# Expert 0's first two chunks in uncut float32, and a new order of the stages ahead of the experts

## The edit

Chunks 0 and 1 of expert 0 (`is_lean`) take tokens, raw weights and gated tiles in float32, one product for three; their low and high halves (`h` stages, and the tokens' low halves) are left out. Chunk 2 and all other experts stay cut, so expert 0's cut weights are still made, but are first needed by chunk 2. The load of expert 2's raw weights, which overwrites expert 0's, waits for the two float32 down products. The three lists are reordered; the transposed attention weights go to bank 6 in place of bank 3, and the last transposes of tokens (`row_bank`) to bank 4.

```diff
+LEAN = 2
...
+        Tf = at([2, HK, WMAX], start=0)
         Hhl = at([2, 2, HK, WMAX], F16, start=0)
-        Hh, Hl = Hhl[:, 0], Hhl[:, 1]
+        Hh, Hl = Hhl[:, :, 0], Hhl[:, :, 1]
...
-        xh0c, xl0c = [at([EK, WMAX], F16)], [at([EK, WMAX], F16)]
+        lean = [at([EK, WMAX], start=4 * MK * WMAX)]
+        xh0c, xl0c = [at([EK, WMAX], F16, start=4 * MK * WMAX)], [at([EK, WMAX], F16)]
...
+            if c < LEAN:
+                lean.append(at([EK, CW], start=(EK * (COLS + CW * (c - 1)))))
+            xh0c.append(at([EK, CW], F16, start=(EK * (COLS + CW * (c - 1)))))
...
-        PE_ORDER = """F20 T00 T01 F210 Q00 F211 Q01 F212 S00 Q02 S01 T10 Q03 S02 T11 S03 q10 A0 k10 V00 v10 q11 k11 V01 v11
+        PE_ORDER = """F20 T00 T01 F210 Q00 F211 Q01 F212 S00 Q02 S01 T10 Q03 S02 T11 S03 q10 k10 A0 v10 V00 q11 k11 V01 v11
                    S10 q12 k12 O00 V02 v12 S11 T20 q13 k13 O01 V03 v13 S12 T21 O02 S13 O03 A1 q20 k20 V10 v20 q21 k21 v21
-                   S20 q22 k22 V11 v22 S21 q23 G00 k23 G01 V12 M0 v23 O10 S22 O11 S23 V13 X00 O12 X01 H00 H01 O13 A2 H02
-                   V20 H03 D00 V21 D01 G10 D02 G11 O20 V22 M1 X10 V23 X11 O21 H10 O22 H11 O23 H12 H13 G20 D10 G21 D11 M2
-                   D12 X20 X21""".split()
+                   S20 q22 k22 V11 v22 S21 q23 G00 k23 G01 S22 V12 M0 v23 S23 O10 O11 V13 X00 X01 A2 O12 V20 H00 O13 V21
+                   H01 H02 V22 H03 O20 D00 V23 D01 G10 O21 G11 O22 M1 O23 D02 X10 X11 H10 H11 H12 G20 H13 G21 M2 D10 D11
+                   X20 X21 D12""".split()
         ACT_ORDER = """F2 W1 U0 U1 U2 B0 T00 T01 q00 v00 U3 q01 v01 E0 B1 q02 v02 T10 q03 v03 T11 L0 q10 A0 v10 B2 q11 P00
-                    v11 q12 P01 v12 T20 q13 I00 P02 v13 T21 I01 P03 L1 A1 q20 v20 q21 v21 q22 N0 P10 G00 G01 q23 v22 P11 K0
-                    v23 X0 P12 X00 L2 X01 H00 h00 P13 H01 A2 h01 H02 h02 H03 h03 N1 G10 P20 G11 P21 K1 X1 X10 X11 P22 H10
-                    h10 P23 H11 h11 H12 h12 H13 h13 I10 I11 N2 G20 G21 K2 X2 X20 X21""".split()
-        DVE_ORDER = """F10 A0 F11 B0 F20 C0 A1 W1 F21 W0 T00 T01 U1 U2 Q00 B1 C1 Q01 A2 E0 B2 Q02 C2 T10 Q03 T11 U3 L0 Q10
-                    R00 Q11 P00 R01 Q12 P01 R02 T20 Q13 P02 R03 T21 P03 L1 O0 N0 Q20 Z0 Q21 R10 Q22 P10 R11 J00 Q23 P11 G0
-                    R12 J01 P12 X00 L2 X01 J02 J03 R13 H00 P13 h00 H01 J04 h01 O1 H02 N1 h02 Z1 H03 J05 h03 R20 R21 P20 G1
-                    P21 R22 X10 X11 P22 R23 H10 P23 h10 H11 O2 h11 N2 H12 h12 Z2 H13 J10 h13 J11 J12 G2 J13 X20 J14 X21
-                    J15""".split()
+                    v11 q12 P01 v12 T20 q13 P02 v13 T21 P03 L1 A1 q20 v20 q21 v21 q22 N0 P10 G00 q23 G01 P11 v22 K0
+                    v23 X0 L2 P12 X00 X01 A2 H00 P13 H01 P20 H02 I00 H03 P21 I01 N1 G10 P22 G11 P23 K1 X1 X10 X11
+                    H10 I10 H11 N2 H12 I11 G20 H13 G21 K2 X2 X20 X21""".split()
+        DVE_ORDER = """F10 A0 F11 B0 F20 C0 A1 W1 F21 W0 T00 T01 U1 U2 Q00 B1 C1 Q01 A2 E0 B2 Q02 C2 T10 Q03 T11 L0 U3 Q10
+                    R00 Q11 P00 R01 Q12 P01 R02 T20 Q13 P02 R03 T21 P03 L1 O0 N0 Q20 Z0 Q21 R10 Q22 R11 P10 Q23 P11 G0
+                    R12 L2 P12 R13 P13 H00 R20 O1 N1 H01 P20 R21 H02 Z1 H03 R22 P21 P22 R23 P23 G1 J00 O2 N2 Z2 H10 J01
+                    J02 H11 J03 J04 H12 J05 J10 H13 J11 J12 G2 J13 X20 J14 X21 J15""".split()
...
+        def is_lean(e, c):
+
+            return isinstance(e, int) and e == 0 and c < LEAN
+
+        def halves(n):
+
+            return n - LEAN * HK
+
+        def token_halves(n):
+
+            return n - LEAN * EK
...
-            return bank[3][0:2 * HEADS, :].bitcast(F16)
+            return bank[6][0:2 * HEADS, :].bitcast(F16)
+
+        def row_bank(c, k):
+
+            return bank[4 if (c, k) == (NCH - 1, 1) else 7]
...
+                if isinstance(e, int) and e == RAW:
+                    sp.wait_ge(dn_mm, LEAN)
                 sp.wait_ge(ew_lo, (e - 1) * 6)
...
-                    A.activation(xh[0][c][:, m, :], bank[7][:, 0:w], ACT.Copy, scale=SXS).then_inc(xs_hi, 1)
+                    A.activation(lean[c][:, m, 0:w] if c < LEAN else xh[0][c][:, m, :], row_bank(c, m)[:, 0:w], ACT.Copy,
+                                 scale=1.0 if c < LEAN else SXS).then_inc(xs_hi, 1)
...
-                if not static or n >= 2:
-                    dve.wait_ge(h_lo, n - 1)
-                V.scalar_tensor_tensor(out=Tt[:, m % 2, 0:w], in0=hidden_bank(static, e, i, 1)[:, 0:w],
-                                       scalar=ST_ / (SXS * SW), in1=sg[:, m % 2, 0:w], op0=ALU.mult,
-                                       op1=ALU.mult).then_inc(t_ready, 1)
+                if not static or n >= LEAN * HK + 2:
+                    dve.wait_ge(h_lo, halves(n - 1))
+                V.scalar_tensor_tensor(out=Tf[:, c, m, 0:w] if is_lean(e, c) else Tt[:, m % 2, 0:w],
+                                       in0=hidden_bank(static, e, i, 1)[:, 0:w],
+                                       scalar=ST_ * SW if is_lean(e, c) else ST_ / (SXS * SW), in1=sg[:, m % 2, 0:w],
+                                       op0=ALU.mult, op1=ALU.mult).then_inc(t_ready, 1)
...
-                pe.wait_ge(h_lo, (j + 1) * HK)
-                pe.wait_ge(h_hi, (j + 1) * HK)
-                if c == 0:
+                if is_lean(e, c):
+                    pe.wait_ge(t_ready, (j + 1) * HK)
+                else:
+                    pe.wait_ge(h_lo, halves((j + 1) * HK))
+                    pe.wait_ge(h_hi, halves((j + 1) * HK))
+                if (LEAN if static and e == 0 else 0) == c:
                     pe.wait_ge(ew_lo, (e + 1) * 6)
...
+                    if is_lean(e, c):
+                        for m in range(HK):
+                            ins = mm(sums(TPC * c + i), Tf[:, c, m, a:a + P], w2_of(wst, par, m),
+                                     start=m == 0 and TPC * c + i in FIRST_IN_BANK, stop=False, skip_group_check=True)
+                        continue
                     ins = cut_products(sums(TPC * c + i),
...
+                        if is_lean(e, c):
+                            mm(dst[:, 1], zero16[:], zero16[:, 0:NSP], start=False, stop=False, skip_group_check=True)
+                            for m in range(HK):
+                                ins = mm(dst[:, 0], w2_of(wst, par, m)[:, k * P:(k + 1) * P], Tf[:, c, m, 0:NSP],
+                                         start=False, stop=False, skip_group_check=True)
+                            continue
...
-                    if c == 0:
-                        pe.wait_ge(ew_lo, e * 6 + 4)
-                    pe.wait_ge(xs_lo, e * (NCH * EK) + EK * (c + 1))
+                    if is_lean(e, c):
+                        pe.wait_ge(ew_in[0], 32)
+                        pe.wait_ge(xs_hi, EK * (c + 1))
+                    else:
+                        if (LEAN if static and e == 0 else 0) == c:
+                            pe.wait_ge(ew_lo, e * 6 + 4)
+                        pe.wait_ge(xs_lo, token_halves(e * (NCH * EK) + EK * (c + 1)))
                     if static and j == 0:
 
                         pe.wait_ge(v_read, MK * NCH)
-                        pe.wait_ge(logit_sub, NCH)
+                        pe.wait_ge(attn_T_ready, NCH)
...
+                    if is_lean(e, c):
+                        for k in range(EK):
+                            ins = mm(hidden_bank(static, e, i, which)[:, 0:w], w13_of(wst, par, which, k, m),
+                                     lean[c][:, k, 0:w], start=k == 0, stop=k == EK - 1)
+                        ins.then_inc(done, 1)
+                        continue
                     cut_products(hidden_bank(static, e, i, which)[:, 0:w],
...
                 elif stage[0] == "A":
                     if c == 0:
                         pe.wait_ge(k16_dma, 32)
-                        pe.wait_ge(tok_read, slots_until(1))
-                    else:
-                        pe.wait_ge(u_ready, MK * c)
+                    pe.wait_ge(logit_sub, c + 1)
                     pe.wait_ge(attn_ready, c + 1)
...
                     pe.wait_ge(attn_T_ready, c + 1)
                     if n == 0:
+                        pe.wait_ge(tok_read, slots_until(1))
                         for m in range(MK):
                             ins = spread(bank[4][:, m * NSP:(m + 1) * NSP], NSP)
                         ins.then_inc(spec_mm, 1)
                         m = 0
-                    if m:
+                    if n:
                         pe.wait_ge(u_ready, n)
                     spread(bank[3][:, 0:w], w).then_inc(aB_mm, 1)
...
-                    bank7_free(stage)
+                    if row_bank(c, m) is bank[7]:
+                        bank7_free(stage)
+                    else:
+                        pe.wait_ge(wo_read, SLOTS)
...
-                    bank7_free(stage)
+                    if row_bank(c, m) is bank[7]:
+                        bank7_free(stage)
+                    else:
+                        pe.wait_ge(y2T_ready, EK * NCH)
```

(34 more changed lines are left out.)

## The computation

```python
h = tok(x)                                       # patches @ W + b, class token, positions, layernorm
h = concatenate([cls_tok, h], axis=1)            # 32 images x 38 tokens x 256
h = h + attn(layernorm(h))                       # q, k, v: 256 -> 512; scan over the tokens; 512 -> 256; layernorm
xt = layernorm(h).reshape(-1, 256)
scores = softmax(xt @ wg)                        # 8 experts
top_scores, sel = top_k(scores.T, 1024)
routed = xt[sel] * top_scores[..., None]
g = silu(einsum('ecd,edh->ech', routed, w1)) * einsum('ecd,edh->ech', routed, w3)   # 256 -> 512
out = h + zeros.at[sel].add(einsum('ech,ehd->ecd', g, w2))                          # 512 -> 256
```

## The kernel as it stood

| what | before |
|---|---|
| median of 3 runs | 469.42 us (469.12 to 470.12) |
| the profiled execution's own time | 472.23 us |
| its span | 470.4 us |
| TensorE busy (PE) | 417.5 us (89%), 3026 products |
| VectorE busy (DVE) | 314.5 us (67%) |
| ScalarE busy (ACT) | 192.7 us (41%) |
| GpSimd busy (POOL) | 95.9 us (20%) |

### Its profile

One profiled execution on the slowest core, in us unless ns is written; L12 is line 12 of the kernel. 1 busy time (PEld: TensorE's weight loads), 2 busy tenths in 40 slices (PEclk: granted clock), 3 DMA queues, 4 the chain that ended last, 5 costly groups with the idle time before them and its releaser, 6 DMA issues.

```text
span 470.4 us, 8113 instructions
## 1 busy us (share of the span) xinstructions
PE 417.5 (89%) x3026; PEld 284.7 (61%) x3026; DVE 314.5 (67%) x668; ACT 192.7 (41%) x376; POOL 95.9 (20%) x100
## 2 busy tenths in 40 slices
PE   6979898997588477688988999999999999999995
PEld 5847466574364254355655776676776676776664
DVE  4977688887856735997696684674674675663353
ACT  5548366563344353423242433433433433433321
POOL 1153110300200200504047051251241241200000
PEclk9979889987876977999999999999999999999998
DMA  8900330000000002200334005004004000000001
GB/s 280 382 2 2 135 133 1 1 1 0 1 0 2 0 0 71 119 1 2 108 141 175 1 2 185 1 0 185 0 0 184 0 0 0 2 2 0 1 35 73
DMA packets 7742, 26.24 MB, mean 56 GB/s; under 512 B 2030, under 2 KB 2510, under 8 KB 6558
## 3 DMA queue, kind: packets, MB, share of 16 engines
q1 hardware_dynamic: 7678, 25.82, 14.9%
q0 software_dynamic: 32, 0.00, 0.0%
HBM read 24.50 MB, written 1.32 MB: 55 GB/s over the span
## 4 chain that ended last, share of the span: by engine, by line
PE 70%; DVE 19%; ACT 4%; issue 4%; DMA 1%; SPq 1%; POOL 0%; DVEq 0%; ACTq 0%
PE bank L1233 21%; PE bank L1234 21%; PE bank L1235 21%; DVE front L1024 2%; DVE front_weights L1031 2%; DVE front L826 2%; DVE stats L834 2%; DMA front<-xT 1%; PE bank L1457 1%; PE bank L1524 1%; PE bank L1515 1%; ACT wh L805 1%; DVE wl L826 1%; ACT front_weights L688 1%; PE bank L1431 1%
## 5 line engine op out<-in xcount | busy, mean ns | idle before, releaser
L1024 DVE SCALAR_TENSOR_TENSOR front<-bank,front 128x384 f32<-128x384 f32 (+1 forms) x96 | 53.3, 555 | 80.1 <-PE bank L1235 79.2
L688 ACT ACTIVATE front_weights<-front 128x384 f16<-128x384 f32 (+1 forms) x96 | 50.2, 523 | 118.7 <-DVE front L1024 118.7
L1233 PE MATMUL bank<-front,wh 128*128 128x386 f16 (+1 forms) x256 | 84.7, 331 | 6.2 <-DVE front L1024 2.6
L1233 PE MATMUL bank<-wh,front_weights 128*128 128x256 f16 x288 | 80.2, 278 | 6.7 <-DVE front_weights L1031 5.4
L1234 PE MATMUL bank<-front,wh 128*128 128x386 f16 (+1 forms) x256 | 84.7, 331 | 0.0
L1235 PE MATMUL bank<-front,wl 128*128 128x386 f16 (+1 forms) x256 | 84.3, 329 | 0.0
L1234 PE MATMUL bank<-wl,front_weights 128*128 128x256 f16 x288 | 80.1, 278 | 0.0
L1235 PE MATMUL bank<-wh,front_weights 128*128 128x256 f16 x288 | 80.1, 278 | 0.0
L1031 DVE TENSOR_TENSOR front_weights<-front,front_weights 128x384 f16<-128x384 f32 (+1 forms) x96 | 64.2, 669 | 20.4 <-ACT front_weights L688 19.6
L678 ACT ACTIVATE front<-bank 128x384 f32<-128x384 f32 (+1 forms) x96 | 46.0, 479 | 77.5 <-PE bank L1235 77.3
L610 POOL TENSOR_TENSOR odd_chunk<-y2T,front 128x384 f32<-128x384 f32 (+1 forms) x42 | 49.0, 1200 | 105.4 <-DMA front<-raw_rows_sp 36.6
(11 more groups left out here) (206 smaller groups left out, 668.2 us busy)
## 6 DMA issues: line engine op xcount, KB each, us to landing
wst<-w SPq DMA_DIRECT2D x8, 1024.0 KB, 5.0
wst<-w SPq DMA_DIRECT2D x8, 512.0 KB, 5.8
front<-score_rows SPq DMA_DIRECT2D x6, 576.0 KB, 6.3
front<-xT SPq DMA_DIRECT2D x4, 576.0 KB, 8.7
wst<-wqkv SPq DMA_DIRECT2D x1, 1536.0 KB, 13.7
front<-xT SPq DMA_DIRECT2D x3, 384.0 KB, 5.2
out_patch<-front SPq DMA_DIRECT2D x3, 384.0 KB, 2.4
wst<-tok_w SPq DMA_DIRECT2D x3, 256.0 KB, 4.7
```

The costliest lines, as they stand in the source:

```text
L688: A.activation(Hh[:, (par + c) % 2, m, 0:w], Tt[:, m % 2, 0:w], ACT.Copy).then_inc(h_hi, 1)
L1024: V.scalar_tensor_tensor(out=Tt[:, m % 2, 0:w], in0=hidden_bank(static, e, i, 1)[:, 0:w], scalar=ST_ / (SXS * SW), in1=sg[:, m % 2, 0:w], ...
L1233: mm(out, ah, bh, start=start and i == 0, stop=False, skip_group_check=free)
```

## Forecast, written ahead of the run

The prediction took the last chunk's attention chain ahead of the search as the bound: statistics some 12 us earlier, less 2 to 4 us of tail growth, left about 9 us, so 460 us, range 451 to 469.

## Timing with the edit

The kernel after takes 450.48 us (median of 4 runs, 448.76 to 450.81); the kernel before, beside it, 469.27 us.

The account below looks back on a forecast made before the run.

Parts of the forecast that it names:

- What sets the end: Ahead of the search, the last chunk's chain (attention transpose, scan, projection, norms, gate) sets the end; a shift there reaches it.
- The attention transpose of the last chunk 8 to 10 us earlier: On TensorE, chunk 2's transpose, put ahead of expert 0's first hidden tiles, was to come 8 to 10 us earlier.
- The price of VectorE's halves: Ahead of the search, twelve VectorE operations (8 low halves, 4 token halves), about 6.7 us, were to go.
- the lead at the projection's statistics: In the last chunk's chain, the projection's statistics were to come some 12 us earlier.
- Float32 at four times a float16 product: On TensorE, float32 products at two to four times the price: at most 8 us more in all at full clock.
- The tail 2 to 4 us longer by the float32 tiles in it: The 26 us tail behind the statistics, with three float32 hidden tiles ahead of the last transposes, was to grow 2 to 4 us.
- The other way, 473 us by float32 tiles queuing at the lower clock: Float32 tiles queue in TensorE ahead of the chain's small products, 16 us more, about 473 us; slower was given 0.14.

## Afterwards

### Why the prediction missed

**What sets the end: right.** The prediction took the last chunk's chain (attention transpose, scan, projection, norms, gate) for the path, and everything behind the search's start to follow. Expert 0's chunk 2, with which the search starts, came 19.8 us earlier (160.78 after 180.62 us) and the kernel 18.8 us.

**The attention transpose of the last chunk 8 to 10 us earlier: the term that failed first.** The prediction took that for putting it ahead of expert 0's first hidden tiles. It came 15.0 us earlier (102.97 after 118.00 us), 5 to 7 us more. What stood ahead of it before was already 10.4 us: TensorE waited 2.44 us for a piece of VectorE's low weights, then ran the 24 products of two tiles in 6.9 us, most of them at 0.32 us, and a projection tile in 1.1 us. The prediction named 111.21 us, inside the first tile, and left that wait out. Another 2.0 us came from swaps in the earlier lists, which it did not price: with those undone the transpose stood at 105.01 us. That part hardly reached the end, as the kernel then took 451.27 us, 0.8 us more. The other 2.6 us no run separates.

**The price of VectorE's halves: near where they stood, too low for the new order.** The prediction put twelve low halves at 0.56 us of work each, 6.7 us in all, without waits, and so the lead at the projection's statistics at some 12 us, 2 to 4 us beyond the transpose's. The lead was 19.9 us, and the stretch from transpose to statistics gave 4.9 of it. Where the eight gated low halves stood before, other steps mostly lay between a tile and its half, and they waited 1.6 us in all for ScalarE (waited for: us in total, times, longest, 100 to 167 us):

```profile
DVE front_weights L1031 <- ACT front_weights L688: 1.6, 2, 1.0
```

Directly behind its own tile, a half costs 0.56 us of work and 0.59 us of waiting. With the eight gated halves put back so, as idle work beside the float32 products, the kernel took 460.05 us and not 450.48: 9.6 us for eight, with TensorE waiting for none of them. In that trace 3.8 us arose ahead of the statistics, some 2 at ScalarE's norm, and 3.0 from down products at a lower clock, so the 9.6 us are not the price of the halves alone.

**Float32 at four times a float16 product: right as a price, wrong as a term.** The upper bound, four times, was met: 0.66 us a product of 384 columns against 0.17. The Trainium skill, "FP8 and Floating Point Precision", under "TensorE Precision Notes", tells of four passes through the array for true FP32; the trace agrees. But the prediction charged up to 8 us for it, 5.4 for the hidden tiles and 2.6 for the down products, taking both kinds at the full clock, and the cut tiles had not run there. Before, the 96 cut hidden products of both chunks took 20.5 us, summed from their starts (in chunk 0 from 110.06 to 116.93, 118.27 to 120.34 and 120.60 to 122.85 us, in chunk 1 another 9.3 us), a good part at 0.32 us each; after, the 64 rows of the float32 tiles take 64 x 0.326 = 20.9 us at the full clock. The term came to 0.4 us for the hidden tiles; at 0.164 us a product the cut ones would have taken 15.7 us, and 5.2 of the 5.4 us would have come. The down products of both chunks, summed likewise, went from 11.8 to 13.1 us, so of the 8 us 1.7 came. TensorE's windows (us, busy us (x instructions) of PE, PEld, DVE, ACT, POOL, then the granted clock), before:

```profile
135.00:145.00 10.00, 6.05 (x53) 4.50 (x51) 5.16 (x12) 4.29 (x8) 0.00 (x0) 0.75 0.00 0
145.00:155.00 10.00, 10.00 (x57) 6.42 (x56) 6.73 (x12) 4.81 (x8) 0.00 (x0) 0.74 0.01 2
```

and after:

```profile
135.00:145.00 10.00, 8.60 (x45) 6.12 (x45) 6.12 (x20) 4.50 (x7) 2.62 (x6) 0.99 0.00 1
145.00:155.00 10.00, 9.27 (x43) 6.34 (x42) 6.16 (x13) 6.55 (x11) 0.00 (x0) 1.00 0.01 2
```

Before, waits cut TensorE's work into pieces, and it ran part of each stretch at 1.2 GHz; after, it runs these through at 2.4 GHz. "TensorE: Matmul & The Clock Gate" of the Trainium skill, Part 1, has the clock follow how busy the array has been. These rows agree in the main, but the busy time of a stretch does not settle its clock: in an execution of the kernel with the weights' cutting put back early, TensorE was busy 8.60 us of 135 to 145 us too, at 0.67.

**The tail 2 to 4 us longer by the float32 tiles in it: it stayed.** This is the second term that failed. From the statistics to the search it took 26.3 us before and 26.4 after. The float32 tiles that now stand there fill a wait of 7.12 us that TensorE had for the norm on ScalarE.

**The other way, 473 us by float32 tiles queuing at the lower clock: did not come.** TensorE is close to it, though: with every float32 hidden product issued twice (20.9 us of TensorE work) the kernel took 469.7 us, 19.2 us more, so added work there reaches the end nearly whole. Of the 20.9 us that these tiles take as they are, 12.1 lie on the kernel's chain.

**The main cause.** The last chunk's attention chain starts 15.0 us earlier and then takes 4.9 us less to its statistics, and the tail behind it does not grow; that takes the order and the float32 tiles together. Float32 in the old order gained 6.6 us (464.07 against 470.71 us): the attention transpose still stood behind two hidden tiles, at 114.42 us. The new order with all tiles cut gained 5.6 us (465.1 us): the transpose came at 104.58 us, but the way from there to the statistics took 40.2 us. With both, the chain starts at 102.97 us and takes 31.4 us, for 18.8 us.

What in the float32 tiles saves the 8.8 us between 40.2 and 31.4 is shown in part. In the new order with float32 tiles, the gated halves put back on VectorE and ScalarE moved the statistics by 3.8 us, the cutting of expert 0's weights put back early by 0.3 us (452.44 us in all, not to be told from 450.48). The tokens' halves, TensorE's waits for halves, and the pace of the cut products, which ran at a clock of 0.66 to 0.87 from 105 to 135 us there (1.00, 1.00 and 0.84 by stretches of 10 us with float32 tiles), were not taken apart.

Open: how much of the gain the clock makes by itself was not tried. The list for the order with cut tiles is one of several; a better one may gain more.

### What to carry to other kernels

Price a step in an in-order list by its work and the wait that it brings with it where it will stand: a low half that needs the high half of another engine cost twice its duration behind its own tile. Two changes that free the same chain, one its start and one its steps, can be worth more together than apart, so try them together before dropping either. Before charging dearer products to TensorE, look at the clock that the cheaper ones ran at; here 96 cut products, broken up by waits, took 20.5 us, and 32 products of four times the price 20.9 us.

### What the runs showed of the hardware

The trace lists a float32 product as two instructions: eight rows for four products, 0.33 us a row of 384 columns, 0.66 us a product, about four times the 0.17 us of a float16 product at the full clock. Float32 weights of 128 x 128 load in 0.19 us where float16 ones take 0.10; beside products of that length the rows still follow 0.33 us apart. The same program can differ by its clock in one stretch: 24 such rows took 7.98 us at a granted clock of 1.00, and 11.05 us in an execution of a near twin where it was 0.67 to 0.79.
